# Residual weights in another bank, down products one pair ahead, the flag and the branch moved up

### What is the reference?

```python
x = x + ga * mamba(layernorm(x) * (1 + ca) + sa)     # 2048 x 128, inner width 256, 16 states
h = layernorm(x) * (1 + cb) + sb
# routing: sigmoid(h @ router_w.T) + bias, 2 of 4 groups, 4 of 16 experts, weights tw scaled by 2.5
y = einsum('etf,efd->etd', silu(h @ gate_w[e]) * (h @ up_w[e]), down_w[e])
routed = einsum('etd,te->td', y, combine)
x = x + gb * (routed + shared_expert(h))
```

### What does the change do?

The residual weights' bank, ps_wres, goes from bank 6 to bank 0, and its wait for uB_far goes. The x products with center and ident move ahead of w_skip. The x2 products of t_one move behind the variance product. The counts of zero products (WARM) change from 2, 3, 3, 10 to 6, 2, 2, 2, 8, three of them in a bank that nothing reads then. Down products follow gate_up by two pairs and not by three; ScalarE weighs pair 1 behind silu 5, pairs 2 and 3 behind silu 6, pair 4 behind silu 7 (before: one behind each of 5 to 8). VectorE weighs pair 5 ahead of raw 8, adds the routed sum ahead of pair 7 (before: ahead of pair 8), and raises the flag ahead of pair 8 (before: behind the output). GpSimd's third piece of low weights waits for h_lo. The branch over the general path is written out and given a hint, marked ahead of the tail.

```diff
@@ -53,6 +53,7 @@
 DOWN = len(DOWN_BANK)
 
 WEIGHED = 4
+WEIGHED_BEHIND = {5: (1,), 6: (2, 3), 7: (4,)}
 LAST_STEPS = 2 * SUB * (PAIRS - 1 - WEIGHED)
 
 FRONT_PE = ["xc_far", "xc_near", "var_far", "mod", "var_near", "taps", "pre_w", "in_far", "conv_far", "in_near", "gates",
@@ -216,10 +217,11 @@
         ps_in, ps_conv = [bank[2], bank[3]], [bank[0], bank[1]]
         ps_Bfar, ps_Bnear, ps_CC, ps_S, ps_rows = bank[6], bank[0][:, 0:OWN], bank[1], bank[4][:, 0:OWN], bank[2]
         ps_pre = [bank[7], bank[3]]
-        ps_wres, ps_bound = bank[6], bank[5]
+        ps_wres, ps_bound = bank[0], bank[5]
         all_pre, all_rows, all_B, all_C = [bank[0], bank[1]], bank[5], [bank[6], bank[7]], [bank[2], bank[3]]
         ps_xc2, ps_x2, ps_var2, ps_logits = (bank[k][:, 0:OWN] for k in (2, 7, 3, 4))
         ps_g, ps_u = [bank[0], bank[1]], [bank[k] for k in UP_BANK]
+        ps_idle = bank[4]
         ps_acc, ps_down = bank[4][:, 0:SUB * DM + DM], [bank[k] for k in DOWN_BANK]
         ps_check = bank[1]
 
@@ -277,13 +279,17 @@
             else:
                 engine.wait_ge(run_done, r - 1)
 
-        def general_path(engine, run):
-
+        def general_path(engine, run, ahead):
+
+            name = engine.engine.name
             engine.wait_ge(flag_ready, 1)
             failed = engine.value_load(flag[0:1, 0:1])
-            with engine.If(failed != 0):
+            engine.br_cond(failed == 0, on_true=f"end_{name}", on_false=f"general_{name}").branch_hint(ahead)
+            with nc.body(f"general_{name}", valid_engines=[engine.engine]):
                 for r in range(1, CHUNKS + 1):
                     run(r)
+                engine.br(f"end_{name}")
+            nc.switch_bb(f"end_{name}")
 
         with nc.Block() as block:
 
@@ -317,8 +323,9 @@
                 load(w_gate, "w_gate", w_big[0])
                 load(w_up, "w_up", w_big[1])
                 load(w_down, "w_down", w_big[2])
+                ahead = sp.mark_branch_hint_location()
                 store(0)
-                general_path(sp, run)
+                general_path(sp, run, ahead)
                 sp.wait_ge(out_done, SUB * 16)
 
             @block.tensor
@@ -444,28 +451,28 @@
                     dve_wait("uB_near")
                     zeros(bank[0], WARM[0])
                     pool_wait("scaled1")
-                    dve_wait("uB_far")
                     pe.wait_ge(w_late, 16)
                     for m in range(TILES):
                         last = mm(ps_wres[:, m * 2 * P:(m + 1) * 2 * P], w_out[:, m * P:(m + 1) * P], flat(scaled[:]))
                     last.then_inc(front_pe.step("res_w"), 1)
                     bound_products(0)
+                    mm(ps_xc2, center[:], x[:, OWN_COLS], stop=False)
+                    mm(ps_x2, ident[:], x[:, OWN_COLS], stop=False)
+                    dve_wait("uzS")
+                    zeros(ps_idle, WARM[1])
                     act_wait("w_skip")
-                    pool_wait("uz")
-                    mm(ps_xc2, center[:], x[:, OWN_COLS], stop=False)
                     for m in range(TILES):
                         mm(ps_xc2, w_skip[:, m, 0], uz[:, m], start=False, stop=False)
-                    mm(ps_x2, ident[:], x[:, OWN_COLS], stop=False)
                     for m in range(TILES):
                         mm(ps_x2, w_skip[:, m, 1], uz[:, m], start=False, stop=False)
                     bound_products(1)
-                    zeros(bank[0], WARM[1])
+                    zeros(ps_idle, WARM[2])
                     dve_wait("t_direct")
                     for m in range(TILES):
                         mm(ps_xc2, w_res[:, m, 0], t_direct[:, m], start=False, stop=False)
                     for m in range(TILES):
                         mm(ps_x2, w_res[:, m, 1], t_direct[:, m], start=False, stop=False)
-                    zeros(bank[0], WARM[2])
+                    zeros(ps_idle, WARM[3])
                     for m in range(TILES):
                         dve_wait(f"hz{m}")
                         mm(ps_xc2, w_res[:, m, 0], hz[:, m], start=False, stop=False)
@@ -473,8 +480,6 @@
                         dve_wait(f"t_one{m}")
                         last = mm(ps_xc2, w_res[:, m, 0], t_one[:, m], start=False, stop=m == TILES - 1)
                     last.then_inc(mid_pe.step("xc"), 1)
-                    for m in range(TILES):
-                        mm(ps_x2, w_res[:, m, 1], t_one[:, m], start=False, stop=False)
 
                 def all_residual():
                     for m in range(TILES):
@@ -544,9 +549,12 @@
                     mm(ps_x2, w_res[:, 0, 1], residue[:, 0], start=False, stop=False)
                     pe.wait_ge(mid_act.sem, mid_act.done("sq", t))
                     mm(ps_var2, ones[:], sq2[:]).then_inc(mid_pe.step("var"), 1)
+                    if t == 0:
+                        for m in range(TILES):
+                            mm(ps_x2, w_res[:, m, 1], t_one[:, m], start=False, stop=False)
                     mm(ps_x2, w_res[:, 1, 1], residue[:, 1], start=False).then_inc(mid_pe.step("x2"), 1)
                     if t == 0:
-                        zeros(bank[0], WARM[3])
+                        zeros(bank[0], WARM[4])
                     pe.wait_ge(mid_act.sem, mid_act.done("h", t))
                     for i in range(SUB):
                         last = mm(ps_logits[:, i * EXPERTS:(i + 1) * EXPERTS], h2[:, i * P:(i + 1) * P], w_router[:])
@@ -555,16 +563,15 @@
                     for q in range(3):
                         gate_up(t, q)
                     unrouted_sum(t)
-                    gate_up(t, 3)
-                    for q in range(4, PAIRS):
+                    for q in range(3, PAIRS):
                         gate_up(t, q)
-                        project_down(t, q - 3)
-                    for q in range(PAIRS - 3, PAIRS):
+                        project_down(t, q - 2)
+                    for q in range(PAIRS - 2, PAIRS):
+                        if q == PAIRS - 1 and t == 0:
+                            pe.wait_ge(check_dve, CHECK_STEPS)
+                            pe.wait_ge(sg_ready, PAIRS - 1)
+                            mm(ps_check[0:1, 0:1], bound[:, 16:17], ones[:, 0:1]).then_inc(check_pe, 1)
                         project_down(t, q)
-                    if t == 0:
-                        pe.wait_ge(check_dve, CHECK_STEPS)
-                        pe.wait_ge(sg_ready, PAIRS - 1)
-                        mm(ps_check[0:1, 0:1], bound[:, 16:17], ones[:, 0:1]).then_inc(check_pe, 1)
 
                 def run(r):
                     def a_wait(step):
@@ -609,8 +616,9 @@
 
                 own_front()
                 own_scan()
+                ahead = pe.mark_branch_hint_location()
                 tail(0)
-                general_path(pe, run)
+                general_path(pe, run, ahead)
 
             @block.scalar
             def _(act):
@@ -779,8 +787,8 @@
                         if q == 3:
                             act.wait_ge(acc_ready, t + 1)
                             nc.scalar.copy(unrouted[:], ps_acc).then_inc(unrouted_ready, 1)
-                        if q >= PAIRS - WEIGHED:
-                            weigh(t, q - PAIRS + WEIGHED + 1)
+                        for weighed_pair in WEIGHED_BEHIND.get(q, ()):
+                            weigh(t, weighed_pair)
 
                 def run(r):
                     def pe_wait(step):
@@ -823,8 +831,9 @@
                         tail(1)
 
                 own_run()
+                ahead = act.mark_branch_hint_location()
                 tail(0)
-                general_path(act, run)
+                general_path(act, run, ahead)
 
             @block.gpsimd
             def _(pool):
@@ -885,6 +894,8 @@
                 def low_weights():
                     dve_wait("t_one1")
                     for piece in range(PIECES):
+                        if piece == 2:
+                            pool.wait_ge(mid_dve.sem, mid_dve.done("h_lo"))
                         units = slice(piece * LOW_PIECE, (piece + 1) * LOW_PIECE)
                         for k in range(2):
                             pool.wait_ge(hi_ready, 2 * (piece * LOW_PIECE // 9) + k + 1)
@@ -909,8 +920,9 @@
                 gates()
                 products()
                 low_weights()
+                ahead = pool.mark_branch_hint_location()
                 tail(0)
-                general_path(pool, run)
+                general_path(pool, run, ahead)
 
             @block.vector
             def _(dve):
@@ -1229,6 +1241,8 @@
                     for i in range(2):
                         for s in range(SUB):
                             at = (2 * (q - 1 - WEIGHED) + i) * SUB + s
+                            if at == 4 * SUB:
+                                dve.wait_ge(all_summed, t + 1)
                             if at >= SUB:
                                 dve.wait_ge(summed, t * LAST_STEPS + at - SUB + 1)
```

(21 more changed lines are left out.)

### Where does the old version spend its time?

The page is one execution under the profiler, slowest core; times in us unless marked ns, Lnnn a source line. Parts: engine busy times, 40 slices in busy tenths (PEclk is TensorE's granted clock), DMA queues, the critical chain, the costliest instruction groups (busy, mean ns, idle before and its releaser), DMA issues.

```text
span 80.3 us, 1380 instructions; the slowest of 8 cores (77.6 to 80.3 us)
## 1 busy us (share of the span) xinstructions
PE 64.9 (81%) x368; PEld 52.9 (66%) x368; DVE 48.1 (60%) x132; ACT 37.3 (46%) x77; POOL 26.4 (33%) x40
## 2 busy tenths in 40 slices
PE   3998999999995019499999999899999999990000
PEld 1343978877772018478987866899999999990000
DVE  0002598852799987399910008777897798698500
ACT  0603895489779101999400144932432876700000
POOL 4200000005669200074799999100000045480000
PEclk9999999999999985555699999999999999999975
DMA  0798399999700000000000000000000000000110
GB/s 0 110 293 257 98 248 285 280 303 345 297 4 0 0 0 0 0 0 0 0 4 0 0 0 0 0 8 0 0 0 4 0 0 8 0 0 0 32 50 8
DMA packets 1964, 5.28 MB, mean 66 GB/s; under 512 B 352, under 2 KB 1120, under 8 KB 1568
## 3 DMA queue, kind: packets, MB, share of 16 engines
q1 hardware_dynamic: 1520, 4.89, 20.7%
q10 hardware_dynamic: 432, 0.26, 1.2%
HBM read 5.02 MB, written 0.13 MB: 64 GB/s over the span
## 4 chain that ended last, share of the span: by engine, by line
PE 64%; DVE 11%; issue 7%; DMA 6%; ACT 2%; ACTq 1%; DVEq 0%
PE bank L327 64%; DMA cvec<-cvec_in 6%; DVE unrouted L1236 2%; DVE v_base L1023 1%; DVE h_lo L1254 1%; DVE h_hi L1252 1%; DVE uB L1088 1%; DVE zC L1083 1%; DVE uC L1079 1%; DVE v_base L1030 1%; ACT w_skip L731 1%; DVE xs L1250 1%; ACT sq L762 1%; DVE unrouted L1242 1%; ACT sq L764 1%
## 5 line engine op out<-in xcount | busy, mean ns | idle before, releaser
L327 PE MATMUL bank<-warm 128*128 128x512 bf16 x30 | 9.5, 461 | 1.3 <-DVE warm L1041 1.3
L899 POOL TENSOR_TENSOR weighed<-weighed 128x512 f32<-128x512 f32 x3 | 3.9, 1294 | 16.8 <-ACT weighed L754 16.8
L327 PE MATMUL bank<-w_down,work 128*128 128x128 f32 x72 | 9.0, 275 | 0.0
L778 ACT ACTIVATE work<-bank 128x512 f32<-128x512 f32 x9 | 5.4, 601 | 7.3 <-PE bank L327 7.3
L327 PEld LDWEIGHTS bank<-w_down,work 128*128 128x128 f32 x72 | 8.5, 192 | 0.0
L1222 DVE TENSOR_TENSOR work<-work,bank 128x512 f32<-128x512 f32 x9 | 6.2, 685 | 1.6 <-ACT work L778 1.0
L327 PEld LDWEIGHTS bank<-warm 128*128 128x128 bf16 x30 | 3.3, 116 | 5.3 <-issue 3.5
L891 POOL TENSOR_TENSOR w_gate_lo<-w_gate,w_gate_hi 128x384 fp32r<-128x384 f32 x6 | 6.3, 1046 | 1.5 <-DVE scale L1111 1.5
L891 POOL TENSOR_TENSOR w_up_lo<-w_up,w_up_hi 128x384 fp32r<-128x384 f32 x6 | 6.0, 1002 | 0.0
L874 POOL TENSOR_SCALAR A_neg<-A_pos 128x32 f32<-128x32 f32 x1 | 0.3, 292 | 16.3 <-ACT A_pos L717 16.3
L327 PE MATMUL bank<-scaled,lates 128*128 128x256 f32 x4 | 2.0, 666 | 4.5 <-DVE uB L1088 4.5
(11 more groups left out here) (195 smaller groups left out, 161.7 us busy)
## 6 DMA issues: line engine op xcount, KB each, us to landing
w_gate<-w_gate_in SPq DMA_DIRECT2D x1, 1152.0 KB, 8.7
w_up<-w_up_in SPq DMA_DIRECT2D x1, 1152.0 KB, 12.0
w_down<-w_down_in SPq DMA_DIRECT2D x1, 1152.0 KB, 14.4
lates<-lates_in SPq DMA_DIRECT2D x1, 272.0 KB, 5.7
setup<-setup_in SPq DMA_DIRECT2D x1, 263.0 KB, 4.9
w_mod<-w_mod_in SPq DMA_DIRECT2D x1, 256.0 KB, 5.0
projs<-projs_in SPq DMA_DIRECT2D x1, 144.0 KB, 5.0
x_sb<-x ACTq DMA_DIRECT2D x1, 128.0 KB, 4.3
```

The source lines that it names most:

```text
L327: return nc.tensor.matmul(out, lhsT, rhs, start=start, stop=stop)
L778: A(sg[:, q % SG_RING], ps_g[q % 2][:], ACT.Silu).then_inc(sg_ready, 1)
L899: G.tensor_add(weighed[:, 0], weighed[:, 0], weighed[:, q]).then_inc(routed_ready, 1)
```

### What were the times without the change?

| | |
|---|---|
| median of 3 runs | 81.89 us (81.65 to 87.25) |
| the profiled execution, its own time | 82.11 us |
| its span, slowest core (core 2) | 80.3 us; the cores 77.6 to 80.3 us |
| mean granted TensorE clock of the cores | 0.906 to 0.930 |

### What was predicted before the run?

TensorE's wait and halved clock set when xc is finished; afterwards VectorE would set the pace. 8 + 0.5 + 0.5 - 0.5 + 1 + 1 = 10.5 us, less 1: 81.9 - 9.5 = 72.4 us, between 69.5 and 77.0.

### Faster or slower?

The edit saved 1.0% of the run time.

| | before | after |
|---|---|---|
| median of 20 runs, us | 82.04 (81.51 to 87.25) | 81.75 (80.64 to 82.74) |
| ratio to before, 95% interval | | 0.9897 [0.9858, 0.9936] |
| spans of the eight cores, profiled execution, us | 77.6 to 80.3 | 75.6 to 80.3 |

The kernel is 1.0% faster by the ratio, about 0.85 us, where 9.5 us were forecast. The medians above take in all executions, the ratio only the fast ones, for in some executions of either kernel the cores of a die run a few per cent slower.

The account below looks back on a forecast made before the run.

Parts of the forecast that it names:

- TensorE's wait for uB: Front: 4.48 us wait, as residual weights write the bank uB_far reads from; in another bank they start near 25.5 us.
- the 36.9 forecast: Front: t_direct ends at 31.56; bounds 0.5, scans 2.83, hz 1.22 and t_one 0.74 then give 36.9 us.
- The clock was to stay up: Front: with residual weights starting near 25.5 us behind six warm products, TensorE's clock was expected to stay up.
- VectorE to set the pace: Front: with w_skip ready near 28 us, VectorE and not TensorE sets the pace; xc done near 37.3, 8 us earlier.
- its strongest way to fail: TensorE loses its clock between 30 and 37 us; chain behind h_lo partly half speed, adding 10 us: 82.5 us; slower 0.03.
- the 0.4 us of the forecast: Front: last t_one at 36.9 us, xc done near 37.3 us.
- The variance product was to come earlier: Second norm: variance product no longer stands behind two t_one products, worth 0.5 us.
- h_hi and h_lo to get short: Behind the norm: h_hi and h_lo no longer run beside GpSimd's subtractions, worth 0.5 us.
- 0.5 us was taken back for slower routing: Behind h_lo: GpSimd has eight pieces of about 1 us left; 0.5 us for slower routing and a possible late low weight.
- The new order of the end: Tail: two down pairs left, routed sum ahead of seventh pair, one weight less behind; output about 1 us earlier.
- The flag was to be known 2.5 us earlier: End: flag about 2.5 us earlier; branch announced ahead shortens the 5 us behind the flag by about 1 us.
- held back for hidden gaps: Whole kernel: 1 us subtracted from the 10.5 us sum for gaps that stay hidden in rows of before.

### Why was the prediction wrong?

The forecast was 72.4 us, 9.5 us less than before; the change brought 1.0% (ratio 0.9897 [0.9858, 0.9936]), about 0.85 us. The main cause is that VectorE's routing, which used to start when GpSimd was nearly through with the low parts of the weights, now runs beside eight of its twelve subtractions. Leaving those eight out makes the changed kernel 3.9 us faster (78.13 us); taking away only the new wait that holds them back until h_lo makes it 3.2 us faster (78.09 us). The second cause, nearly as large, is TensorE's clock, which falls in a new gap: ten zero products in that gap give 3.1 us (78.64 us). Both together, without the eight subtractions, give 75.42 us.

Point by point:

- TensorE's wait for uB was to go and the residual weights to start near 25.5 us. Right: they start at 25.7 us in the trace after, w_skip is ready at 28.2, t_one at 36.05 us on the slowest core, even ahead of the 36.9 forecast.
- The clock was to stay up, VectorE to set the pace, and xc (the centred sum, whose square starts the second norm) to be done near 37.3 us, 8 us earlier. This step failed twice. First, the clock. The skip products run twice as fast as before, end at 30.3 us, and then TensorE waits 2.44 us for the bounds of the decay check that VectorE forms behind t_direct. Seven of eight cores have a mean granted clock of 0.50 to 0.56 in the stretch from 34 to 40 us, where 0.50 is 1.2 GHz, and eight t_direct products take 3.62 us instead of 1.89 at 2.4 GHz. The square of xc starts at 41.4 to 42.6 us on them and at 39.0 us on the one core that kept its clock. The forecast named this as its strongest way to fail, but charged it to the chain behind h_lo and gave it little chance; the bounds' place behind t_direct in VectorE's order foretold it. The Trainium skill (TensorE: Matmul & The Clock Gate, Part 1) says that the array gets its clock at half or at full rate, set by how busy the engine has just been. The trace agrees for this stretch: there is no level but 0.50 and 1.00 in it, and with the gap filled it is 1.00 on all eight cores. Second, TensorE sets the pace even at full clock. Behind the bounds it has 5.9 us of products in a row, so that xc follows the last t_one by 2.6 us (on the core that kept its clock, and on all eight with the gap filled) and not by the 0.4 us of the forecast; with the clock lost it is 5.9 us.
- The variance product was to come earlier and h_hi and h_lo to get short, for 1 us. Right for h_lo: from the start of the square to the end of h_lo it is 3.9 us, 5.3 before on the slowest core. But routing starts from the logits, and they gain little. Their input is ready 0.4 us sooner, then their product starts 0.6 us behind it instead of 0.2, as the moved x2 products of t_one and eight zero products stand ahead of it. The square to the routing's first step on VectorE is 5.0 us, 5.2 before on the slowest core.
- 0.5 us was taken back for slower routing. This is the step that cost most. From the square of xc to combs, the routing's last step, the changed kernel needs 20.0 to 20.9 us and without the eight subtractions 16.9: the term is 3.1 to 4.0 us. Before the change it was 17.0 to 17.5, so what was won ahead of h_lo is lost with it. An eight-column step of 0.16 us takes up to 1.03 us, as it does not pass a subtraction but waits until one has ended. Nor is every step hit: raw (silu of the gate times up), 128x512 with one operand in PSUM, takes 0.67 us beside a subtraction that starts at the same time. The Trainium skill (SBUF — State Buffer, "two separate sides") says that VectorE and GpSimd share a port pair under an exclusive lock, held for a whole instruction, which a VectorE operation with two inputs in SBUF needs. By that rule, the trace agrees for tensor_tensor: a step of 8 columns with two such inputs waits, raw with one does not. VectorE's late raw then holds TensorE, for 1.5 us on six cores and for 2.30 on the two slowest, where the clock falls once more. With down products only two pairs behind gate_up, nothing else stands ahead of this one in TensorE's order; whether three pairs would have covered the wait was not tried beside the held subtractions.
- The new order of the end was to bring the output 1 us earlier. Wrong in sign: combs to the output takes 13.0 us on most cores, 12.3 to 13.0 before. With the old order of down products and weighings put back in the kernel with the gap filled and the wait gone, it takes 11.9 us, and the kernel 75.60 us instead of 77.01. The forecast had no term for GpSimd's additions of the weighed pairs. Run in a row they hold up two steps of the decay check on VectorE by 1.0 to 1.1 us ahead of raw 7, whose silu is ready; from raw 7 on both orders take 6.67 us.
- The flag was to be known 2.5 us earlier, and the branch announced ahead to take 1 us off the 5 us behind it. The output to the end of the span takes 3.4 to 4.6 us instead of 4.6 to 5.5: about as forecast. The flag now falls 1.4 us ahead of the output, and 0.5 us earlier than before on the slowest core. From the flag to the end it is 4.8 to 6.0 us, 4.6 to 5.5 before, so no run shows the term as it was meant, 1 us off the stretch behind the flag; what came nearer is the end to the output. The two were not tried apart.

Stage by stage, on the slowest core of each profiled execution (core 2 before, core 0 after; 82.11 and 81.98 us):

| stretch | change forecast, us | measured, us |
|---|---|---|
| start to the square of xc | -8 | -3.4 |
| square of xc to combs | -0.5 | +3.8 |
| combs to the output | -1 | +0.65 |
| output to the end of the span | -1 | -0.9 |
| held back for hidden gaps | +1 | |
| span | -9.5 | +0.1 |

Even the kernel with the gap filled and the eight subtractions left out, 75.42 us, is 3.0 us above the forecast. It has TensorE's pace in xc (its square starts at 38.5 to 39.3 us, not at 37.3) and the new end (13.3 us from combs to the output, not the 11.9 that the forecast comes to).

### What carries over to other kernels?

When work in front of a stage gets faster, look at what an engine off the path does at that moment: GpSimd's block had been hidden behind a slow front, and with the front faster and two thirds of the block held back, VectorE's many short steps fell onto it. Price such an overlap by steps, not by bytes: each short VectorE step with two inputs in SBUF can cost one whole GpSimd instruction. And taking away a wait that had cost TensorE its clock is worth its full size only if no other gap takes its place; follow the engine's order to the next wait, and fill that one before counting the gain.

### What did the runs show of the hardware?

- With a wait of 2.4 us on TensorE, seven of eight cores lost the clock and the eighth did not, in each of the three profiled kernels that have this wait at full length. Which core is spared differs (core 5 after the change, core 4 with only the wait for h_lo taken away), so the slowest core always paid there. Behind the change's second wait, for raw 1, the clock fell on the two cores that waited 2.30 us and not on the six that waited 1.5. With the gap filled, the cores' spans lie within 1.3 us of each other (75.7 to 77.0).
- A single-input step is hit too in some cases: in the kernel with the subtractions not held back, a VectorE tensor_scalar over 32 columns took 0.98 us beside them and 0.18 us without.
- In the profiled execution with the gap filled, cores 4 to 7 had a granted clock of 0.81 from about 58 to 73 us, cores 0 to 3 one of 1.00. From combs to the output cores 4 to 7 took 13.0 us, as cores 0, 2 and 3 did, so it set no time there.
- GpSimd loses little in this contest: its subtraction of 128x384 elements takes 0.99 us alone and 1.00 to 1.03 us beside the routing, while VectorE's steps take up to six times as long.
